# Attention sums on TensorE: a tile's two heads taken together, alternating between the lower and the upper 64 columns

## The chip, the cores and the metric

The kernel runs on one core of a Trainium2 chip. The metric is the device time of one execution in microseconds, as a median over runs. A core has TensorE (PE; its weight loads are listed as PEld), VectorE (DVE), ScalarE (ACT), GpSimd (POOL), the queue of SyncE (SP) and 16 DMA engines. TensorE multiplies a stationary operand (here 128 rows by 64 columns) with a moving one (128 rows by 392 columns) and adds the result into PSUM. A stationary operand of 64 columns takes half of the array's columns; its results land in the lower 64 partitions of PSUM or in the upper 64. A 32-bit product is carried out as two passes, so each instruction below leaves two records of a weight load and two of a matmul.

## The reference, cut to what matters

The program is four graph layers on 3125 nodes with 128 features and 100000 edges. The change is in the second, which is two attention layers of 4 heads with 32 features each:

```python
h = (x @ W).reshape(n, H, C)
a_src = jnp.einsum('nhc,hc->nh', h, att_src)
a_dst = jnp.einsum('nhc,hc->nh', h, att_dst)
e = jax.nn.leaky_relu(a_src[src] + a_dst[dst], NEG_SLOPE)
m = jax.ops.segment_max(e, dst, num_segments=n)
ex = jnp.exp(e - m[dst])
denom = jax.ops.segment_sum(ex, dst, num_segments=n)
alpha = ex / denom[dst]
out = jax.ops.segment_sum(alpha[:, :, None] * h[src], dst, num_segments=n)
```

## The kernel before

The edges are held as a dense matrix of counts (how many edges lead from source s to destination d), so the sums over edges become products: for one head, out[c, d] = sum over s of h[s, c] x count[s, d] x exp(...). `gat_sums` (L1465 and on) does this once for each of the two attention layers.

The sources lie in NT = 25 tiles of 128 partitions. The destinations are cut in two halves of 1568 columns (`HALF`), the heads in two groups of two. This gives 4 parts; a part is 25 tiles x 2 heads = 50 units (`UNITS`), so a layer has 200 units and both have 400. Unit n works on part `i`, tile `t` and head `k`; `kk` is 0 or 1, the head's place in its group, and `u` is its number in the part. For each unit:

- VectorE's `peak(n)` (L1598) writes the scores to z, which has four buffers (they print as `h` and `acc`);
- ScalarE takes the exponential in place (L1561);
- VectorE multiplies it with the counts into p (L1637, the *weighing*) and raises `weighed`. p has three buffers, `p[n % 3]`: two lie in one old tile (printed as `acc` or `acc2`), one is called `p`. Ahead of it stands `used >= n - 2`: the products of unit n - 3, which read this buffer, must be over;
- TensorE multiplies hw (64 columns: 32 features and 32 ones, which sum the weights) with p in four pieces of 392 columns (L1703) and raises `used`. Head 0 goes to the lower 64 partitions of PSUM, head 1 to the upper 64, in the same four banks.

VectorE issues `peak(n + 2)` ahead of the weighing of unit n. Nothing else orders the engines but these semaphores; each engine runs its instructions in program order.

Beside this each part is prepared and finished in small portions, hung on certain units. For the next part TensorE makes eight *lifts* (L1674 and L1675, four full-width matmuls each) after units 24, 26, ... 38, ScalarE copies them (`lay`, L1528). For the part before, ScalarE copies the sums out of PSUM (`keep`, L1534), TensorE transposes them after units 4, 5 and 6 (`cross`, L1683) and back after 17, 18 and 19 (`go_back`, L1692), and VectorE divides them and adds the bias. After the last unit of the layer the same is done with nothing beside it; this is the *tail*.

Of the kernel before, what the change touches and what calls it, by code (L numbers as in the profile page):

```python
# [15 lines left out]
NT = -(-N_NODES // P)  # L16
# [18 lines left out]
HEADS, HC = 4, 32  # L35
# [1166 lines left out]
PIECE = HALF // 4  # L1202
# [262 lines left out]
def gat_sums(nc, m, hw, a_src, b_row, top, att_rep, hwT):  # L1465
# [3 lines left out]
    pieces = [slice(q * PIECE, (q + 1) * PIECE) for q in range(4)]  # L1469
    acc, acc2, h_ = (r.rearrange("p t f -> p (t f)") for r in (m.acc[:, :, :], m.acc2[:, :, :], m.h[:, :, :]))  # L1470
    with phase(nc) as (sb, ps, sem, block_):
# [8 lines left out]
        p = [acc2[:, 0:HALF], acc2[:, HALF:2 * HALF], sb("p", [P, HALF])[:, :]]  # L1480
        saved = sb("saved", [P, HALF])[:, :]
        body = saved[:, 0:BLOCKS * 2 * HC]
        psum = ps("sums", [P, 8, 512])
        peaked, exped, weighed, used = (sem(n) for n in ("peaked", "exped", "weighed", "used"))
# [6 lines left out]
        def banks(i):  # L1491

            return i % 2 * 4
# [10 lines left out]
        def of_unit(n):  # L1504

            i, u = n // UNITS, n % UNITS
            h, g = parts[i]
            return i, h, u // 2, 2 * g + u % 2, u % 2

        @block.sync  # L1510
        def _(sp):
            for n in range(len(parts) * NT):
                h = parts[n // NT][0]
                if n >= 2:
                    sp.wait_ge(weighed, 2 * (n - 1))
                sp.dma_start(count[:, n % 2, :], m.ac_dram[n % NT][:, 1, h * HALF:(h + 1) * HALF]).then_inc(count_in[n % 2], 16)
# [141 lines left out]
        @block.tensor  # L1658
        def _(pe):
            def lift(j, r):  # L1660

                h, g = parts[j]
                kk, kind, pair = r // 4, r % 4 // 2, r % 2
                pe.wait_ge(diag_made, 2 * j + kk + 1)
                if r >= 2:
                    pe.wait_ge(laid, 16 * j + 2 * (r - 1))
                elif j >= 2:
                    pe.wait_ge(put, j - 1)
                from0 = h * HALF % P
                tops = (diag, shared)[kk][:, :, :].rearrange("p b n -> p (b n)")  # L1670
                for q in (2 * pair, 2 * pair + 1):
                    out = psum[:, banks(j) + r % 2 * 2 + q % 2, 0:PIECE]
                    at0 = h * HALF + q * PIECE
                    nc.tensor.matmul(out, att_rep[:, 2 - kind, 2 * g + kk, :], hwT[:, at0:at0 + PIECE], start=True, stop=False)  # L1674
                    last = nc.tensor.matmul(out, minus[:, :], tops[:, from0 + q * PIECE:from0 + (q + 1) * PIECE], start=False, stop=True)  # L1675
                last.then_inc(lifted, 1)

            def cross(i, bs):

                pe.wait_ge(kept, 4 * (i + 1))  # L1680
                for b in bs:
                    w = min(P, HALF - b * P)
                    last = nc.tensor.transpose(psum[0:w, banks(i) + b // 4, b % 4 * P:(b % 4 + 1) * P], saved[:, b * P:b * P + w], m.ident[:, :])  # L1683
                if bs[-1] == BLOCKS - 1:
                    last.then_inc(across, 1)

            def go_back(i, bs):

                pe.wait_ge(curved, i + 1)
                for b in bs:  # L1690
                    w = min(P, HALF - b * P)
                    last = nc.tensor.transpose(psum[0:2 * HC, banks(i) + b // 4, b % 4 * P:b % 4 * P + w], y[0:w, b * 2 * HC:(b + 1) * 2 * HC], m.ident[0:w, 0:w])  # L1692
                if bs[-1] == BLOCKS - 1:
                    last.then_inc(back, 1)

            for r in range(8):
                lift(0, r)
            for n in range(last_unit):
                i, h, t, k, kk = of_unit(n)
                u = n % UNITS  # L1700
                pe.wait_ge(weighed, n + 1)
                for q, piece in enumerate(pieces):
                    last = nc.tensor.matmul(psum[kk * 2 * HC:(kk + 1) * 2 * HC, banks(i) + q, 0:PIECE], hw[:, t, k, :], p[n % 3][:, piece], start=t == 0, stop=t == NT - 1)  # L1703
                last.then_inc(used, 1)
                if i:
                    if u == 4:
                        cross(i - 1, range(0, 5))
                    if u == 5:
                        cross(i - 1, range(5, 9))
                    if u == 6:  # L1710
                        cross(i - 1, range(9, BLOCKS))
                    if u == 17:
                        go_back(i - 1, range(0, 5))
                    if u == 18:
                        go_back(i - 1, range(5, 9))
                    if u == 19:
                        go_back(i - 1, range(9, BLOCKS))
                if i + 1 < len(parts) and 24 <= u < 40 and u % 2 == 0:
                    lift(i + 1, (u - 24) // 2)
            i = len(parts) - 1  # L1720
            cross(i, range(BLOCKS))
            go_back(i, range(BLOCKS))
# [214 lines left out]
```

## Time and profile before

| | |
|---|---|
| time, median of 3 runs | 6568.34 us (6564.71 to 6571.1) |
| profiled execution, span | 6569.3 us; nothing lies around it that the page lists, and it stands 1.0 us above the median |
| TensorE matmuls, busy | 4443.9 us (68%) |
| VectorE busy | 3983.6 us (61%) |
| ScalarE busy | 1581.7 us (24%) |
| products of the attention sums (L1703) | 741.7 + 377.5 us |

The shares are means over stages with different limits. The stage of the change has to be read by itself, from 3053 us to 3762 us for the first attention layer and from 4162 us to 4875 us for the second. In the rows, a start and a duration are in microseconds unless they are marked ns, "idle before" is how long the engine did nothing just before, and the arrow names who ended that. PEclk is the granted clock of TensorE, where 1.00 is full speed.

### The profile page before, as it was taken

How to read it: one execution, taken by the hardware profiler on the slowest of the kernel's cores; microseconds unless marked ns; L12 is line 12 of the kernel's file. 1: busy time of each engine (PE TensorE's matmuls, PEld its weight loads, DVE VectorE, ACT ScalarE, POOL GpSimd, SP SyncE). 2: the span in 40 equal slices, each digit the busy share in tenths (PEclk: the TensorE clock that was granted, in tenths of full speed). 3: DMA queues.
4: the chain of work that ended last, by engine and by line, in shares of the span. 5: the costliest groups of instructions: out<-in, count | busy, mean ns of one | idle time of the engine just before them, and what ended most of it. 6: DMA issues, size and time to landing. Idle time of an engine off the chain costs nothing. (4 is left out here: it accounts for less than half of the span.)

```text
span 6569.3 us, 52785 instructions
## 1 busy us (share of the span) xinstructions
PE 4443.9 (68%) x15998; PEld 2526.9 (38%) x15998; DVE 3983.6 (61%) x4424; ACT 1581.7 (24%) x1860; POOL 1580.0 (24%) x1634
## 2 busy tenths in 40 slices
PE   3611202249998998998888799788878887444443
PEld 1100000035554554895333289333334443333333
DVE  6621213879887876888999999899980010111112
ACT  0100000002689301444555410345540003000000
POOL 1677777300000000000000000000000002777776
PEclk9999999999999999557999955899999998555555
DMA  3100101072578316453333366233326656222222
GB/s 59 20 14 11 17 10 19 18 283 69 150 205 238 89 59 213 143 163 104 113 113 113 98 199 177 83 109 113 113 91 257 250 225 182 52 53 53 53 53 57
DMA packets 624212, 729.36 MB, mean 111 GB/s; under 512 B 96362, under 2 KB 556424, under 8 KB 604726
## 3 DMA queue, kind: packets, MB, share of 16 engines
q1 hardware_dynamic: 571812, 669.98, 33.2%
q0 software_dynamic: 52144, 56.00, 3.7%
q8 instruction: 158, 2.59, 0.2%
q14 instruction: 98, 0.79, 0.0%
HBM read 542.42 MB, written 183.38 MB: 110 GB/s over the span
## 5 line engine op out<-in xcount | busy, mean ns | idle before, releaser
L1100 POOL DMA_INDIRECT ring<-rel_dram,rel_pair x806 | 766.3, 951 | 4560.1 <-POOLq L68 4314.9
L898 PE MATMUL total<-to,from 128*128 128x384 f32 x2816 | 938.0, 491 | 33.9 <-issue 28.2
L1703 PE MATMUL sums<-acc,hw 128*64 128x392 f32 x2144 | 741.7, 502 | 137.4 <-DVE acc L1637 137.0
L1180 PE MATMUL total<-ring,onehot 128*128 128x128 f32 x1612 | 415.5, 439 | 584.9 <-DMA ring<-rel_dram,rel_pair 584.3
L517 POOL DMA_INDIRECT cells_dram<-rec,place x742 | 730.6, 985 | 226.0 <-issue 218.4
L898 PEld LDWEIGHTS total<-to,from 128*128 128x128 f32 x2816 | 522.9, 190 | 449.3 <-issue 121.7
L1135 DVE TENSOR_SCALAR onehot<-iota,loc_pair 128x128 f32<-128x128 f32 x806 | 183.6, 291 | 811.9 <-PE total L1180 811.9
L706 PE MATMUL alike<-right,left 18*128 18x512 bf16 x352 | 174.2, 616 | 733.6 <-DVE top L666 630.7
L1180 PEld LDWEIGHTS total<-ring,onehot 128*128 128x128 f32 x1612 | 357.3, 324 | 643.0 <-issue 642.9
L1703 PEld LDWEIGHTS sums<-acc,hw 128*64 128x64 f32 x2144 | 268.4, 137 | 577.1 <-issue 304.0
L1703 PE MATMUL sums<-p,hw 128*64 128x392 f32 x1056 | 377.5, 500 | 62.7 <-DVE p L1637 62.5
L1561 ACT ACTIVATE acc<-acc,a_src 128x1568 f32<-128x1568 f32 x200 | 320.5, 1602 | 352.2 <-DVE acc L1598 352.2
L1561 ACT ACTIVATE h<-h,a_src 128x1568 f32<-128x1568 f32 x200 | 320.4, 1602 | 351.9 <-DVE h L1598 351.9
L1768 PE MATMUL total<-strip,xl 128*128 128x512 f32 (+1 forms) x1050 | 403.6, 547 | 1.6 <-ACT xl L1775 1.6
L1598 DVE SCALAR_TENSOR_TENSOR h<-steep,a_src,flat 128x1568 f32<-128x1568 f32 x200 | 367.7, 1838 | 40.8 <-ACT steep L1528 40.8
L1450 DVE CUSTOM_DVE_ANT_0 acc<-row,mask 128x3136 f32<-128x3136 f32 x100 | 342.2, 3422 | 68.6 <-ACT mask L1380 59.4
L1598 DVE SCALAR_TENSOR_TENSOR acc<-steep,a_src,flat 128x1568 f32<-128x1568 f32 x200 | 367.5, 1837 | 0.0
L706 PEld LDWEIGHTS alike<-right,left 18*128 18x128 bf16 x352 | 27.5, 110 | 874.7 <-DVE top L666 729.2
L636 DVE CAST lo_i<-rows 128x128 int32<-128x128 f32 x11 | 3.2, 294 | 589.6 <-DMA rows<-cells_dram 589.4
L834 ACT ACTIVATE stage<-total 128x768 f32<-128x768 f32 x313 | 251.0, 802 | 452.5 <-PE total L898 452.2
L1450 DVE CUSTOM_DVE_ANT_0 dump<-row,mask 128x3136 f32<-128x3136 f32 x100 | 342.1, 3421 | 4.8 <-ACT mask L1380 4.1
L855 DVE TENSOR_TENSOR to<-iota,acc 128x1024 f32<-128x1024 f32 x176 | 215.6, 1225 | 146.3 <-PE total L898 146.1
(346 smaller groups left out, 5991.4 us busy)
## 6 DMA issues: line engine op xcount, KB each, us to landing
strip<-ac_dram SPq DMA_DIRECT2D x100, 1600.0 KB, 6.5
count<-ac_dram SPq DMA_DIRECT2D x200, 784.0 KB, 4.2
ac_dram<-stage SPq DMA_DIRECT2D x625, 192.0 KB, 2.5
lo_row<-lo_dram SPq DMA_DIRECT2D x44, 1024.0 KB, 7.0
h<-ac_dram SPq DMA_DIRECT2D x26, 1600.0 KB, 8.3
acc<-ac_dram SPq DMA_DIRECT2D x24, 1600.0 KB, 8.2
rel_dram<-rows SPq DMA_DIRECT2D x25, 1024.0 KB, 5.4
mask_dram<-mask SPq DMA_DIRECT2D x25, 800.0 KB, 5.2
```

The costliest lines, as they stand in the source:

```text
L517: pool.indirect_dma_start(m.cells_dram[:, :], bass.IndirectOffsetOnAxis(ap=m.place[:, j:j + 1], axis=0), m.rec[:, j, :], None).then_inc(mo ...
L706: last = nc.tensor.matmul(out, left[:, :], right[q % 2][:, at0:at0 + 512], start=True, stop=True, skip_group_check=True)
L834: nc.scalar.activation(stage[:, i % STAGES, 0:n, :, :].rearrange("p c k d -> p c (k d)"), spots[:, spot:spot + n, 0:WIDTH], ACT.Copy).then ...
L855: v.tensor_tensor(to[:, b, :, 1, :], mid(m.iota[:, :], BB), bc(m.ends_col[:, 1, cols], P), ALU.is_equal).then_inc(marked, 1)
L898: nc.tensor.matmul(spots[:, at(spot), 0:WIDTH].rearrange("p o n -> p (o n)"), from_[:, n % RING, u, :], to[:, n % RING, u, :, :].rearrange ...
L1100: pool.indirect_dma_start(ring[:, j % SLOTS, :], None, m.rel_dram[:, :], bass.IndirectOffsetOnAxis(ap=m.rel_pair[:, j:j + 1], axis=0)).the ...
L1180: last = nc.tensor.matmul(total[:, at(col, D)], onehot[:, j % U, :], ring[:, j % SLOTS, :], start=False, stop=False, skip_group_check=True)
L1450: v.tensor_tensor_reduce(dump[i % 2][:, 0:2 * HALF], row[:, k, 0:2 * HALF], mask[T % MASKS][:, 0:2 * HALF], 1.0, -BIG, ALU.add, ALU.max, t ...
L1561: nc.scalar.activation(z[n % 4], z[n % 4], ACT.Exp, bias=a_src[:, 1, t, k:k + 1]).then_inc(exped, 1)
L1598: v.scalar_tensor_tensor(z[n % 4], steep[:, i % 2, kk, :], a_src[:, 0, t, k:k + 1], flat[:, i % 2, kk, :], ALU.add, ALU.max).then_inc(peak ...
L1703: last = nc.tensor.matmul(psum[kk * 2 * HC:(kk + 1) * 2 * HC, banks(i) + q, 0:PIECE], hw[:, t, k, :], p[n % 3][:, piece], start=t == 0, st ...
L1768: last = nc.tensor.matmul(total[:, cols], xl[:, t, :], into[:, cols], start=t == 0, stop=t == NT - 1)
```

## The change

TensorE's program no longer takes a unit when it is weighed. At an even unit it waits until that unit and the next, the other head of the same tile, are both weighed. It then takes piece 0 of head 0, piece 0 of head 1, piece 1 of head 0, and so on: eight matmuls that alternate between the lower and the upper 64 columns, with `used` raised by 2 after the last. At an odd unit it has no products. What hangs on units (`cross`, `go_back`, `lift`) stays at its unit's place in the loop, and so comes behind the pair.

```diff
             for n in range(last_unit):
                 i, h, t, k, kk = of_unit(n)
                 u = n % UNITS
-                pe.wait_ge(weighed, n + 1)
-                for q, piece in enumerate(pieces):
-                    last = nc.tensor.matmul(psum[kk * 2 * HC:(kk + 1) * 2 * HC, banks(i) + q, 0:PIECE], hw[:, t, k, :], p[n % 3][:, piece], start=t == 0, stop=t == NT - 1)
-                last.then_inc(used, 1)
+                if kk == 0:
+                    pe.wait_ge(weighed, n + 2)
+                    for q, piece in enumerate(pieces):
+                        for k_ in range(2):
+                            last = nc.tensor.matmul(psum[k_ * 2 * HC:(k_ + 1) * 2 * HC, banks(i) + q, 0:PIECE], hw[:, t, k + k_, :], p[(n + k_) % 3][:, piece],
+                                                    start=t == 0, stop=t == NT - 1, skip_group_check=True)
+                    last.then_inc(used, 2)
                 if i:
```

TensorE's program before, units 24 to 27 of the first part, with the first two lifts. Each line is an instruction (x3: three like it follow), out<-in with buffer numbers:

```order
L1703 MATMUL sums_36769<-acc2,hw_34194 64x392 [waits weighed_36772]
L1703 MATMUL sums_36769<-acc2,hw_34194 64x392 x3
L1674 MATMUL sums_36769<-hwT_34200,att_rep_34199 128x392 [waits diag_made_36774]
L1675 MATMUL sums_36769<-diag_36764,minus_36763 128x392
L1674 MATMUL sums_36769<-hwT_34200,att_rep_34199 128x392
L1675 MATMUL sums_36769<-diag_36764,minus_36763 128x392
L1703 MATMUL sums_36769<-acc2,hw_34194 64x392 [waits weighed_36772]
L1703 MATMUL sums_36769<-acc2,hw_34194 64x392 x3
L1703 MATMUL sums_36769<-p_36767,hw_34194 64x392 [waits weighed_36772]
L1703 MATMUL sums_36769<-p_36767,hw_34194 64x392 x3
L1674 MATMUL sums_36769<-hwT_34200,att_rep_34199 128x392 [waits diag_made_36774]
```

The lift stands between the two heads of a tile (units 24 and 25), and every head has a wait of its own.

TensorE's program of the change at the same place, from unit 24 on (units 24 and 25 both read buffers in `acc2`, units 26 and 27 one in `p` and one in `acc2`):

```order
L1705 MATMUL sums_36769<-acc2,hw_34194 64x392 [waits weighed_36772]
L1705 MATMUL sums_36769<-acc2,hw_34194 64x392 x7
L1674 MATMUL sums_36769<-hwT_34200,att_rep_34199 128x392 [waits diag_made_36774]
L1675 MATMUL sums_36769<-diag_36764,minus_36763 128x392
L1674 MATMUL sums_36769<-hwT_34200,att_rep_34199 128x392
L1675 MATMUL sums_36769<-diag_36764,minus_36763 128x392
L1705 MATMUL sums_36769<-p_36767,hw_34194 64x392 [waits weighed_36772]
L1705 MATMUL sums_36769<-acc2,hw_34194 64x392
L1705 MATMUL sums_36769<-p_36767,hw_34194 64x392
L1705 MATMUL sums_36769<-acc2,hw_34194 64x392
L1705 MATMUL sums_36769<-p_36767,hw_34194 64x392
L1705 MATMUL sums_36769<-acc2,hw_34194 64x392
```

The lift has moved behind both heads, one wait stands ahead of eight products, and the products of the two heads alternate. The order on the other engines is the same.

## Rows read from the trace of the kernel before

**Rows 1.** Costliest groups of the page, and one line's instructions (ns min/median/max, first and last start).

```profile
L1598 DVE SCALAR_TENSOR_TENSOR h<-steep,a_src,flat 128x1568 f32<-128x1568 f32 x200 | 367.7, 1838 | 40.8 <-ACT steep L1528 40.8
L1561 ACT ACTIVATE acc<-acc,a_src 128x1568 f32<-128x1568 f32 x200 | 320.5, 1602 | 352.2 <-DVE acc L1598 352.2
L1703 PE MATMUL sums<-p,hw 128*64 128x392 f32 x1056 | 377.5, 500 | 62.7 <-DVE p L1637 62.5
...
L1703 PE MATMUL sums<-acc,hw x2144: 492/492/916, 3053.1 to 4870.5; 128*64 128x392 f32 x195
```

**Rows 2.** Busy time of each engine in stretches of 100 us.

```profile
core 0: us, PE busy (x) PEld busy (x) DVE busy (x) ACT busy (x) POOL busy (x), PEclk, DMA share, GB/s
3400.00:3500.00 100.00, 82.16 (x249) 30.55 (x247) 100.00 (x61) 48.64 (x35) 0.00 (x0) 1.00 0.36 113
```

**Rows 3.** Timeline of VectorE, two tiles' steady work (start, duration).

```profile
3305.58 1.78 DVE L1637 SCALAR_TENSOR_TENSOR p<-acc,count 128x1568 f32<-128x1568 f32 x1
3307.28 1.84 DVE L1598 SCALAR_TENSOR_TENSOR acc<-steep,a_src,flat 128x1568 f32<-128x1568 f32 x1
3309.05 1.78 DVE L1637 SCALAR_TENSOR_TENSOR acc<-h,count 128x1568 f32<-128x1568 f32 x1
3310.75 1.84 DVE L1598 SCALAR_TENSOR_TENSOR acc<-steep,a_src,flat 128x1568 f32<-128x1568 f32 x1
3312.51 1.78 DVE L1637 SCALAR_TENSOR_TENSOR acc<-h,count 128x1568 f32<-128x1568 f32 x1
```

**Rows 4.** Timeline of TensorE, the same stretch; each row is one unit.

```profile
3307.42 2.85 PE L1703 MATMUL sums<-p,hw 128*64 128x392 f32 x8 [0.62 <-DVE p L1637]
3310.88 2.85 PE L1703 MATMUL sums<-acc,hw 128*64 128x392 f32 x8 [0.62 <-DVE acc L1637]
```

**Rows 5.** Waits of VectorE, 3050 to 4880 us (total, times, longest).

```profile
DVE h L1598 <- ACT steep L1528: 20.3, 2, 11.7
DVE share L1603 <- PE sums L1683: 12.7, 2, 6.3
```

**Rows 6.** Timeline of TensorE between two lifts.

```profile
3332.15 1.86 PE L1703 MATMUL sums<-p,hw 128*64 128x392 f32 x5
...
3333.84 0.49 PE L1703 MATMUL sums<-p,hw 128*64 128x392 f32 x1
3333.90 0.49 PE L1703 MATMUL sums<-acc,hw 128*64 128x392 f32 x1
3334.17 0.49 PE L1703 MATMUL sums<-p,hw 128*64 128x392 f32 x1
3334.23 0.49 PE L1703 MATMUL sums<-acc,hw 128*64 128x392 f32 x1
...
3336.30 0.93 PE L1674 MATMUL sums<-hwT,att_rep 128*128 128x392 f32 x2
...
3339.13 1.86 PE L1703 MATMUL sums<-acc,hw 128*64 128x392 f32 x5
```

**Rows 7.** Timeline of TensorE's weight loads between two later lifts.

```profile
3354.46 0.14 PEld L1703 LDWEIGHTS sums<-p,hw 128*64 128x64 f32 x1 [0.19 <-issue]
3354.46 0.19 PEld L1703 LDWEIGHTS sums<-acc,hw 128*64 128x64 f32 x2
```

**Rows 8.** Timeline of all engines, the end of the first attention layer.

```profile
3755.12 3.48 DVE L1637 SCALAR_TENSOR_TENSOR acc<-acc,count 128x1568 f32<-128x1568 f32 x2
...
3757.66 3.84 PE L1703 MATMUL sums<-acc,hw 128*64 128x392 f32 x14
3761.54 0.89 ACT L1534 ACTIVATE saved<-sums 128x392 f32<-128x392 f32 x2 [6.41 <-PE sums L1703]
```

**Rows 9.** Timelines of TensorE and its weight loads behind idle gaps.

```profile
3053.07 7.02 PE L1703 MATMUL sums<-acc,hw 128*64 128x392 f32 x16 [6.32 <-DVE acc L1637]
...
3053.78 0.23 PEld L1703 LDWEIGHTS sums<-acc,hw 128*64 128x64 f32 x1 [0.42 <-issue]
3054.44 0.23 PEld L1703 LDWEIGHTS sums<-acc,hw 128*64 128x64 f32 x1 [0.42 <-issue]
...
4589.77 4.54 PE L1703 MATMUL sums<-p,hw 128*64 128x392 f32 x8 [1.86 <-DVE p L1637]
```

**Rows 10.** Busy time and granted clock in stretches, columns as in group 2.

```profile
3053.00:3058.00 5.00, 4.92 (x11) 2.16 (x12) 5.00 (x4) 2.17 (x2) 0.00 (x0) 0.50 0.11 15
3058.00:3075.00 17.00, 14.53 (x44) 5.26 (x42) 17.00 (x11) 8.01 (x5) 0.00 (x0) 1.00 0.40 138
...
4590.90:4594.20 3.30, 3.30 (x6) 0.90 (x4) 3.30 (x3) 1.60 (x1) 0.00 (x0) 0.53 0.56 219
...
5600.00:6500.00 900.00, 371.88 (x1435) 319.74 (x1434) 167.31 (x718) 0.00 (x0) 681.59 (x718) 0.50 0.21 53
```

## Prediction

> **What bounds the kernel now.** I read the page's groups first, then the busy table of the stretch that the change touches, then its timelines engine by engine, and last who waited for whom. The changed line makes the attention sums of the two attention layers; its first record starts at 3053.1 us and its last at 4870.5 us [rows 1]. These are 2144 + 1056 = 3200 records, two passes for each of 400 units x 4 pieces, and the idle time in front of them ends on VectorE's weighing [rows 1]. In the table VectorE is busy in 100.00 of 100.00 us while TensorE is not [rows 2]. The timeline of VectorE shows why: one unit is a peak and a weighing, started 1.76 and 1.70 us apart, so 3.46 us a unit with nothing between, and 6.93 us for the two heads of a tile [rows 3]. TensorE works 2.85 us a unit and then waits 0.62 us for the next weighing [rows 4]. In both layers' sums the only waits listed for VectorE on TensorE's sums are the reciprocal's, 12.7 us in 2 cases, which is the tail [rows 5]. So VectorE sets the pace, and TensorE counts only where it makes VectorE wait, or in the tail.
>
> **Does VectorE wait for TensorE after the change?** Nothing is removed: 3200 passes before and after. What moves is when they may start, and what is behind them. p has three buffers; the weighing of unit 2m+1 writes the buffer of unit 2m-2, so it waits until the products of 2m-2 are counted. That unit now starts only with its partner, when 2m-1 is weighed, and is counted only when all 16 passes are done. Queued behind that wait on VectorE are all later peaks, and behind those ScalarE's exponentials. The time allowed: the weighing at 3305.58 releases TensorE at 3307.42 (1.84 us later), and the weighing two units on starts at 3312.51 [rows 3, 4]. So a pair of heads has 5.09 us from its first pass to VectorE's next need, less 0.04 us for the release (last pass over at 3757.66 + 3.84 = 3761.50, ScalarE on at 3761.54 [rows 8]). Before, the first unit of the pair was released a unit earlier and this wait had no part in anything.
>
> **How long 16 alternating passes take.** One unit: 2.85 us, its passes 0.33 us apart, the last one 0.49 us long [rows 1, 4]. Two bounds. Below: both column groups run side by side throughout, so a pair is as long as a unit plus the shift of 0.06 us, 2.91 us. Above: one after another, (2.85 - 0.49) + 8 x 0.33 + 0.49 = 5.49 us. The trace shows side-by-side work already. Where TensorE is late (the stretches with lifts) passes on p and acc start at 3333.84 and 3333.90, then 3334.17 and 3334.23: two passes in one interval of 0.33 us, unslowed [rows 6]. The second head joins when the first has four passes left, so the pair takes 3336.30 - 3332.15 = 4.15 us. In the new order a pass of the other half is never more than two places away, so I take the lower bound, 2.91 us. It leaves 5.09 - 0.04 - 2.91 = 2.14 us: no wait. Even 4.15 us would leave 0.90 us.
> A rule speaks against this. The row shows two weight loads for different halves both starting at 3354.46 while a product runs [rows 7]. The Trainium skill, "TensorE: Matmul & The Clock Gate", section "Part 3: Packing small matmuls — row/col tiling", says that a weight load overlaps running matmuls only where the row group differs, and here both heads use all rows; "TensorEngine Tiling (Array Packing)", section "Key Properties", says that different tiles load and multiply in parallel. By the first the pair would take the upper bound and the sum would be that of the first rival below; by the second the lower one. The rows side with the second.
>
> **Lifts, turns and what is queued behind them.** A lift (8 full-width passes) takes 3339.13 - 3336.30 = 2.83 us [rows 6]. There are 8 in each of three parts, 48 in both layers, each behind a pair now. Pair and lift are 2.91 + 2.83 = 5.74 us of 6.93: hidden. Before, they were 3339.13 - 3332.15 = 6.98 us, 0.05 us more than VectorE's 6.93, and VectorE's waits list none of it [rows 5]. Lifts start up to a unit later; ScalarE's copies of them then end about 2.9 + 2.8 + 0.9 = 6.6 us after the pair's start (0.89 us is what two such copies take in the tail [rows 8]), the exponential behind them takes 1.60 us [rows 1], and VectorE needs it only some 12 us after that start (three units and a peak): hidden. The transposes of the part before are fewer and as well placed. The loads of counts hang on VectorE's counter: unmoved.
>
> **The clock.** This is where I expect a loss. TensorE's work is the same but now comes as 2.91 us in 6.93 us, with 4.0 us idle where there were 0.62 us. At 3053 us, after 6.32 us idle, the passes are 0.65 us apart, granted clock 0.50, the lower level of 1.2 GHz; at 3058 us and after the granted clock is 1.00, the upper level of 2.4 GHz [rows 9, 10]. After an idle gap of 1.86 us before 4589.77 it falls too, to 0.53 of full over the 3.30 us from 4590.90, through which TensorE works [rows 9, 10]. At 5600 to 6500 us, where TensorE's work comes in short bursts between waits for data, it stays at 0.50 [rows 10]. An idle stretch of 4.0 us in each pair lies between the gaps of 1.86 and 6.32 us, so I expect the clock to fall again and again. A pair at the lower level throughout: 0.71 to the second pass [rows 9], 6 x 0.655, the shift of 0.06 and 0.92 for the last (the longest pass [rows 1]) = 5.62 us; 5.62 + 0.04 - 5.09 = 0.57 us that VectorE waits. But a pair with only part of it slow is in time: the slack is 2.14 us and a slow pass costs 0.33 us more, so at least seven of eight pairs of passes must be slow. And a slow pair is 5.6 us of unbroken work, while after 3053.07 the clock was back within 5 us of such work. The price per layer is thus between 0 and 76 pairs without a lift x 0.57 = 43 us, 0 to 87 us in all. I take one pair in ten at full price, 152 x 0.1 x 0.57 = 9 us, a choice near the low end, because the first slow pair warms the next. The Trainium skill, "TensorE: Matmul & The Clock Gate", section "HAM oscillation — how this bites in real kernels", warns of idle gaps between bursts in just this way; the rows at 3053 and 4590 us agree that gaps lower the clock.
>
> **Ends.** The first pair of each layer starts cold at 3056.5 instead of 3053.07 and then has the full price at most: 2 x 0.57 = 1.1 us, already in the choice in part; I add 1. Tail: the last weighing is over at 3755.12 + 3.48 = 3758.60, and the copies start at 3761.54 [rows 8]. After, the last pair starts at 3758.66 and takes 2.91: 3761.6, the same; the pair before it ends 0.5 us earlier, so TensorE is warm. If it were not, 5.62 - 2.91 = 2.7 us a layer.
>
> **Sum.** 0 (VectorE's work) + 0 (lifts) + 9 (clock) + 1 (starts) + 0 (tail) = +10 us on the profiled span of 6569.3 us, which lies 1 us above the median of 6568.34. 6568 + 10 is 6578; as the start's 1 us is partly in the 9, I state 6577 us. About 13 us, 0.2%, is what a measurement of this kernel can tell from no change (the three runs shown spread over 6.4 us).
>
> **Rivals.**
> - *The halves do not overlap in this order* (both now write the same bank at once; before, the second head was two pieces behind in another one, which the rows do not show shared). Then VectorE waits 5.49 + 0.04 - 5.09 = 0.44 us a pair: 200 x 0.44 = 88 us, and a pair comes every 6.93 + 0.44 = 7.37 us. With a lift behind it it comes every 5.42 + 2.83 = 8.25 us, 0.88 more: 48 x 0.88 = 42 us. Sum 130 us, 6698 us. It decides as soon as a pair takes more than 5.05 us. For it: the bank, and the rule above. Against: the passes and loads side by side [rows 6, 7]. Chance 0.14.
> - *The clock stays low through most of the stage.* Overlap as I say, but the pairs are slow often: 13 to 87 us, 6581 to 6655 us. For it: the gap of 4.0 us in every pair, and the stretch at 5600 us. Against: a slow pair leaves only 6.93 - 5.62 = 1.3 us idle. Chance 0.20.
> - *Faster.* If VectorE did lose time behind the lifts before, in a way the waits do not list, 48 x 0.05 = 2.4 us come back, and a tail that overlaps better gives nothing; more than 13 us has no source in the rows. Below 6568 us: 0.06, of which 0.03 beyond 0.2%.
> - *The change does nothing that counts* is my forecast, with its small clock losses, 6568 to 6581 us: chance 0.60.
>
> **How the numbers follow.** The likeliest case gives 6577, its own range 6566 to 6582. To hold 8 in 10 the range needs most of the second rival too, and leaves the first out: 6561 to 6640. Within 0.2%: 0.60 + 0.03; slower: 0.14 + 0.20 = 0.34; faster: 0.03.
>
> **What would show it.** In the changed profile: passes of both halves 0.06 us apart in one interval of 0.33 us, a pair over in 2.9 us where the granted clock is 1.00; idle of 4 us in front of each pair; granted clock below 1.00 on the mean of the stage; VectorE waiting for TensorE's sums at the weighing in a small minority of 200 pairs, 0.6 us at most each; lifts without effect; first copy of the tail 3 us after the last weighing. I am wrong if a warm pair takes over 5 us, if the weighing waits in most pairs, or if the clock never recovers outside the lifts.

## The result: 0.26% slower, and the profile after

The changed kernel takes 6587.41 us (median of 9 runs, 6578.84 to 6590.86) against 6567.98 us before (9 runs), ratio 1.0026, 95% interval 1.0017 to 1.0036, so 11 to 24 us more; the two medians are 19.4 us apart. The profiled execution has a span of 6582.2 us, 12.9 more than before.

The page's groups after. They answer to [rows 1]; the columns are the same:

```profile
L1705 PE MATMUL sums<-acc,hw 128*64 128x392 f32 x2144 | 792.7, 651 | 328.3 <-DVE acc L1637 173.5
...
L1705 PE MATMUL sums<-p,hw 128*64 128x392 f32 x1056 | 530.0, 663 | 167.5 <-DVE acc L1637 167.5
...
L1598 DVE SCALAR_TENSOR_TENSOR h<-steep,a_src,flat 128x1568 f32<-128x1568 f32 x200 | 368.9, 1844 | 42.7 <-ACT steep L1528 42.7
```

The 3200 passes (a pass is one matmul record) are all there. Their mean is 651 to 663 ns instead of 500, and TensorE idles 496 us ahead of them. VectorE's work is what it was.

I measure the stage from the start of a layer's first weighing to the start of the first copy of its tail. These are the two layers before, as stretches of the busy table (us, PE, PEld, DVE, ACT, POOL, granted clock, DMA share, GB/s), which answer to [rows 2]:

```profile
3051.20:3761.50 710.30, 614.42 (x1870) 238.79 (x1870) 707.40 (x416) 352.48 (x271) 0.00 (x0) 1.00 0.35 111
4160.70:4871.00 710.30, 615.05 (x1870) 239.06 (x1870) 707.40 (x416) 351.69 (x270) 0.00 (x0) 0.99 0.35 111
```

And after:

```profile
3047.30:3765.10 717.80, 475.73 (x1870) 177.93 (x1870) 708.20 (x416) 352.03 (x271) 0.00 (x0) 0.82 0.34 110
4166.00:4884.70 718.70, 473.88 (x1870) 177.58 (x1870) 708.42 (x416) 351.38 (x271) 0.00 (x0) 0.82 0.34 110
```

The layers are 7.5 and 8.4 us longer, 15.9 us together. TensorE is busy 474 to 476 us instead of 614 to 615, since two passes now often share their time, and its granted clock is 0.82 instead of 1.00. Outside them the profile after is 3.0 us shorter; where the first layer starts differs by several microseconds between runs (3046.5 to 3058.6 us in the nine profiles). The 3.5 us between 15.9 and the 19.4 of the medians stays unassigned; it lies within the interval.

Who VectorE waits for, in the same stretch as [rows 5] (total, times, longest):

```profile
DVE share L1603 <- PE sums L1683: 16.1, 2, 8.0
DVE acc L1637 <- PE sums L1705: 7.2, 13, 1.3
...
DVE p L1637 <- PE sums L1705: 3.3, 9, 0.4
```

Two rows are new: 22 of 400 weighings wait for TensorE. A pair at the upper level looks like this in TensorE's timeline, against [rows 6], where the second head joined only for the last four passes:

```profile
3124.71 0.54 PE L1705 MATMUL sums<-p,hw 128*64 128x392 f32 x1 [1.97 <-DVE acc L1637]
3124.72 0.54 PE L1705 MATMUL sums<-acc,hw 128*64 128x392 f32 x1
3125.09 0.49 PE L1705 MATMUL sums<-p,hw 128*64 128x392 f32 x1
3125.10 0.49 PE L1705 MATMUL sums<-acc,hw 128*64 128x392 f32 x1
...
3127.07 0.49 PE L1705 MATMUL sums<-p,hw 128*64 128x392 f32 x1
3127.07 0.49 PE L1705 MATMUL sums<-acc,hw 128*64 128x392 f32 x1
3131.64 0.54 PE L1705 MATMUL sums<-acc,hw 128*64 128x392 f32 x1 [4.08 <-DVE p L1637]
```

Sixteen passes are over in 3127.07 + 0.49 - 3124.71 = 2.85 us, both halves within 0.01 us of each other, in the same banks. Then comes an idle gap of 4.08 us. The weight loads of the two halves run side by side too, while passes run:

```profile
3125.09 0.14 PEld L1705 LDWEIGHTS sums<-p,hw 128*64 128x64 f32 x1 [0.18 <-issue]
3125.10 0.14 PEld L1705 LDWEIGHTS sums<-acc,hw 128*64 128x64 f32 x1
```

A pair at the lower level (granted clock 0.51 over its 5.48 us), and the weighing that it makes late (units 42 to 45 of the first layer):

```profile
3202.74 5.48 PE L1705 MATMUL sums<-acc,hw 128*64 128x392 f32 x16 [4.08 <-DVE acc L1637]
3204.36 1.79 DVE L1637 SCALAR_TENSOR_TENSOR p<-h,count 128x1568 f32<-128x1568 f32 x1
...
3206.06 1.85 DVE L1598 SCALAR_TENSOR_TENSOR acc<-steep,a_src,flat 128x1568 f32<-128x1568 f32 x1
...
3208.34 1.79 DVE L1637 SCALAR_TENSOR_TENSOR acc<-h,count 128x1568 f32<-128x1568 f32 x1 [0.44 <-PE sums L1705]
```

The pair ends at 3208.22 and the weighing starts at 3208.34, where VectorE was free at 3207.9. Of the 200 pairs of both layers 77 run wholly at the upper level in 2.85 us; 48 of these are the pairs directly behind a lift. Another 94 take 4.2 to 4.5 us and have both levels in them, and 29 take 5.2 to 5.5 us, at the lower level throughout or nearly so (granted clock 0.50 to 0.54). Every one of the 20 late weighings in the steady part, 0.24 to 0.53 us each, stands behind one of the 29; behind the other 9 VectorE has an instruction for another part in between and so needs the buffer later. These delays sum to 4.4 us in the first layer (9 times) and 5.2 us in the second (11 times).

The rest is at the end of each layer. Weighing 197 of the first layer, before:

```profile
3753.42 1.78 DVE L1637 SCALAR_TENSOR_TENSOR p<-h,count 128x1568 f32<-128x1568 f32 x1
```

The end of the first layer after, which answers to [rows 8] and begins with the same weighing:

```profile
3753.84 1.79 DVE L1637 SCALAR_TENSOR_TENSOR p<-h,count 128x1568 f32<-128x1568 f32 x1 [0.44 <-PE sums L1705]
3755.55 1.78 DVE L1637 SCALAR_TENSOR_TENSOR acc<-acc,count 128x1568 f32<-128x1568 f32 x1
3755.69 0.54 PE L1705 MATMUL sums<-acc,hw 128*64 128x392 f32 x1 [1.97 <-DVE p L1637]
...
3758.05 0.49 PE L1705 MATMUL sums<-p,hw 128*64 128x392 f32 x1
3758.66 1.79 DVE L1637 SCALAR_TENSOR_TENSOR acc<-acc,count 128x1568 f32<-128x1568 f32 x1 [1.33 <-PE sums L1705]
3760.51 4.55 PE L1705 MATMUL sums<-acc,hw 128*64 128x392 f32 x16 [1.97 <-DVE acc L1637]
3765.10 1.67 ACT L1534 ACTIVATE saved<-sums 128x392 f32<-128x392 f32 x4 [10.06 <-PE sums L1705]
```

The last weighing (3758.66) waits 1.33 us for the pair before it, though that pair is at full speed; and the last pair takes 4.55 us, behind an idle gap of 1.97 us, with a mean granted clock of 0.62. From weighing 197 to the copies it is 3765.10 - 3753.84 = 11.26 us. Before it was 3761.54 - 3753.42 = 8.12 us: 3.14 us a layer, 6.3 us in all. The sum: 9.6 + 6.3 = 15.9 us.

### The profile page after: what moved, and what is told of

The parts are those of the page before. It is cut to its first block and busy times, and to the rows that moved or that the text cites. A ratio compares the mean times of both kernels' runs of the same rounds, so it can differ in the third digit from the quotient of the medians.

```text
span 6582.2 us, 52785 instructions
## 1 busy us (share of the span) xinstructions
PE 4168.6 (63%) x15998; PEld 2405.9 (37%) x15998; DVE 3984.1 (61%) x4424; ACT 1580.6 (24%) x1860; POOL 1581.0 (24%) x1634
## 5 line engine op out<-in xcount | busy, mean ns | idle before, releaser
L1705 PE MATMUL sums<-acc,hw 128*64 128x392 f32 x2144 | 792.7, 651 | 328.3 <-DVE acc L1637 173.5
L1705 PE MATMUL sums<-p,hw 128*64 128x392 f32 x1056 | 530.0, 663 | 167.5 <-DVE acc L1637 167.5
```

The costliest lines, as they stand in the source:

```text
L1705: last = nc.tensor.matmul(psum[k_ * 2 * HC:(k_ + 1) * 2 * HC, banks(i) + q, 0:PIECE], hw[:, t, k + k_, :], p[(n + k_) % 3][:, piece], star ...
```

## The experiments

Each is compared by the length of the two layers' stages (first weighing to first copy of the tail, from its profile; 710.3 and 710.3 before, 717.8 and 718.7 changed) and by its time against the kernel before.

**In order (e1).** The alternation alone is undone.

```diff
-                    for q, piece in enumerate(pieces):
-                        for k_ in range(2):
+                    for k_ in range(2):
+                        for q, piece in enumerate(pieces):
```

> The changed kernel with one edit: TensorE still waits for both heads of a tile, but takes the four pieces of head 0 and then the four of head 1. Theory A (the alternation is what makes the two halves run side by side from the first pass; the clock is the cost): a warm pair takes 4.15 us as between the lifts before the change, 12 intervals instead of 8, so it has only 0.9 us of slack and more pairs are late where the clock is low; first weighing to first copy of the tail 725 to 750 us a layer against 718.3 us in the changed kernel. Rival (the order inside a pair is worth nothing, joining the heads does it all): 718 us a layer, the same late weighings of 0.5 us.

Measured: 6619.33 us, ratio 1.007 (1.0053 to 1.0087); layers 729.2 and 732.9 us; 34 late weighings, most by 0.91 us, the last of each layer by 2.76. TensorE's timeline:

```profile
3406.51 4.22 PE L1705 MATMUL sums<-acc,hw 128*64 128x392 f32 x16 [2.71 <-DVE acc L1637]
3413.44 1.86 PE L1705 MATMUL sums<-p,hw 128*64 128x392 f32 x5 [2.71 <-DVE acc L1637]
```

A pair takes 4.22 us with 2.71 us idle. The granted clock is 0.95, better than in the changed kernel, and still the kernel is slower: a pair with less slack is late by more and more often. So of the two parts of the change the joining of the heads is what costs, and the alternation gives 25.6 of its 41.5 us back (the stages of both layers, 1462.1 against 1436.5 and 1420.6 us). Theory A holds.

**Kept warm (e2).** Idle products behind each pair without a lift (but for the last pair of a part), into columns that nothing reads.

```diff
                     last.then_inc(used, 2)
+                    if u < 48 and (i + 1 == len(parts) or not 24 <= u < 40):
+                        for r in range(8):
+                            nc.tensor.matmul(psum[:, banks(i) + r % 4, PIECE:512], att_rep[:, 1, k, :], hwT[:, 0:512 - PIECE], start=False, stop=False, skip_group_check=True)
```

> The changed kernel with eight idle products added behind each pair that has no lift (into columns of PSUM that nothing reads, so the result is the same), to keep TensorE at work in the idle stretch. Theory A (late weighings come from the low clock): the granted clock stays near 1.00 in the stage, no late weighing of 0.5 us is left, the last pair of a layer takes 2.9 us; what stays is the wait of 1.3 to 1.4 us ahead of the last weighing. A layer takes 710.3 + 1.4 = 711.7 us, 3 us in all above the kernel before. Rival (VectorE is late because the two halves together hold it up, or by the joined wait itself, whatever the clock): the late weighings stay, 718 us a layer or more.

Measured: 6584.27 us, ratio 1.0015 (1.0006 to 1.0025); layers 713.3 and 713.2 us. The late weighings of about 0.5 us fell from 20 to 6, the wait of the last one stayed (1.41 us), and the last pair is fast again. The granted clock of the first layer:

```profile
3053.80:3767.00 713.20, 541.23 (x3022) 292.61 (x3022) 707.70 (x416) 351.99 (x271) 0.00 (x0) 0.94 0.34 111
```

It rose from 0.82 to 0.94 but not to 1.00, so my figure of 711.7 was 1.5 us short: the filler fills 2.0 us of the gap and leaves about 2 us idle, and the 6 weighings that are still late cost 1.5 us a layer. I expected 3 us above the kernel before; the layers show 5.9, and the times 10. With the clock higher, more work on TensorE makes the stage 5.0 us a layer shorter. That is the clock's share, and VectorE is not slowed by the two halves running together.

**A ring of seven buffers (e3).** The pairs as in the change, but VectorE never needs a buffer of the pair in work.

```diff
-        z = [h_[:, 0:HALF], h_[:, HALF:2 * HALF], acc[:, 0:HALF], acc[:, HALF:2 * HALF]]
-        p = [acc2[:, 0:HALF], acc2[:, HALF:2 * HALF], sb("p", [P, HALF])[:, :]]
+        z = [h_[:, 0:HALF], h_[:, HALF:2 * HALF], acc[:, 0:HALF], acc[:, HALF:2 * HALF], acc2[:, 0:HALF], acc2[:, HALF:2 * HALF], sb("p", [P, HALF])[:, :]]
...
-                if n >= 4:
-                    dve.wait_ge(weighed, n - 3)
+                if n >= 7:
+                    dve.wait_ge(used, n - 6)
...
-                if n >= 3:
-                    dve.wait_ge(used, n - 2)
-                v.scalar_tensor_tensor(p[n % 3], z[n % 4], FLOOR, count[:, n // 2 % 2, :], ALU.min, ALU.mult).then_inc(weighed, 1)
+                v.scalar_tensor_tensor(z[n % 7], z[n % 7], FLOOR, count[:, n // 2 % 2, :], ALU.min, ALU.mult).then_inc(weighed, 1)
```

> The changed kernel, with the seven buffers of z and p made one ring of seven and the weighing done in place, so that VectorE never needs a buffer of the pair that is in work. Theory A (the whole loss is VectorE waiting for a buffer of p, and the slow last pair): the clock falls as in the changed kernel (about 263 us of the 718 at the lower level), but no weighing is late; a layer takes 710.3 us plus 0 to 2.5 us for a last pair that is slow, 0 to 5 us above the kernel before. Rival (the low clock or the joined heads cost elsewhere too, on ScalarE's copies or the lifts): the layer stays above 714 us.

Measured: 6577.72 us, ratio 1.0002 (0.9993 to 1.0012); layers 710.9 and 712.3 us, no late weighing at all, as I had expected. Its first layer and the end of it:

```profile
3051.90:3762.80 710.90, 474.81 (x1870) 178.82 (x1870) 707.39 (x416) 351.93 (x271) 0.00 (x0) 0.82 0.34 111
```

```profile
3755.80 3.49 DVE L1634 SCALAR_TENSOR_TENSOR acc<-acc,count 128x1568 f32<-128x1568 f32 x2
3755.94 4.19 PE L1702 MATMUL sums<-h,hw 128*64 128x392 f32 x16 [2.69 <-DVE h L1634]
3759.97 2.80 PE L1702 MATMUL sums<-acc,hw 128*64 128x392 f32 x16
3762.82 1.67 ACT L1533 ACTIVATE saved<-sums 128x392 f32<-128x392 f32 x4 [7.00 <-PE sums L1702]
```

The clock is as low as in the changed kernel, 0.82, and costs nothing until the end. There the pair before the last is slow (4.19 us here, 5.49 us in the second layer), the last one queues behind it, and the copies start 0.6 and 2.0 us later after weighing 197 than before the change; that is all that the layers are longer. So the low clock hurts through two paths: the buffer that VectorE wants back, and the end of the layer, where the tail waits for the last products. The last two weighings stand back to back again.

**One half (e4).** The same products, but both heads of a tile in one half of the columns, tiles alternating; the heads' sums are mixed, so it computes something else.

```diff
+                            half = k_ if t == NT - 1 else t % 2
-                            last = nc.tensor.matmul(psum[k_ * 2 * HC:(k_ + 1) * 2 * HC, banks(i) + q, 0:PIECE], hw[:, t, k + k_, :], p[(n + k_) % 3][:, piece],
-                                                    start=t == 0, stop=t == NT - 1, skip_group_check=True)
+                            last = nc.tensor.matmul(psum[half * 2 * HC:(half + 1) * 2 * HC, banks(i) + q, 0:PIECE], hw[:, t, k + k_, :], p[(n + k_) % 3][:, piece],
+                                                    start=t < 2 and k_ == 0, stop=t == NT - 1, skip_group_check=True)
```

> The changed kernel, but both heads of a tile go to the same half of the columns (lower for even tiles, upper for odd ones; only the last tile is as before), so the sums of the two heads are mixed and the output is not the reference's; the number and the size of the products are the same. Theory A (passes overlap only between halves): a warm pair takes 5.5 us, 0.44 us too long, every pair is late and those with a lift by 1.3 us: +65 us a layer, +130 us in all, 6698 us, with the granted clock near 1.00 since TensorE is idle for 1.9 us a pair only. Rival (the alternation of instructions, not of halves, gives the overlap): 2.9 us a pair and 6585 us.

Measured: 6783.97 us, ratio 1.0319 (1.0302 to 1.0336); layers 818.8 and 819.1 us. TensorE between two lifts:

```profile
3399.82 5.48 PE L1706 MATMUL sums<-acc,hw 128*64 128x392 f32 x16
3405.23 0.93 PE L1674 MATMUL sums<-hwT,att_rep 128*128 128x392 f32 x2
```

The pair takes 5.48 us at full speed and is late by 0.50 us, with a lift by 1.30. So the overlap is between halves of the array. I had 65 us a layer and it is 108.5. The clock still fell (0.93 of full in the first layer), and 19 of the first layer's weighings came 2.2 to 3.0 us late; I had the clock near 1.00.

**The end by unit (e5).** The changed kernel with units 196 to 199 taken one by one.

```diff
-                if kk == 0:
+                if n >= last_unit - 4:
+                    pe.wait_ge(weighed, n + 1)
+                    for q, piece in enumerate(pieces):
+                        last = nc.tensor.matmul(psum[kk * 2 * HC:(kk + 1) * 2 * HC, banks(i) + q, 0:PIECE], hw[:, t, k, :], p[n % 3][:, piece],
+                                                start=t == 0, stop=t == NT - 1, skip_group_check=True)
+                    last.then_inc(used, 1)
+                elif kk == 0:
```

> The changed kernel, but the last four units of each layer (196 to 199) are taken one by one as before the change. Theory A (the end of each layer costs 3.1 us of its own: 1.41 us in which the last weighing waits for the pair 196 and 197, and 1.7 us of a slow last pair): the last weighing does not wait and the copies of the tail start 8.1 us after the start of weighing 197, as before the change; a layer takes 714.5 to 715.5 us, the late weighings of 0.5 us elsewhere stay, 6 us in all less than the changed kernel. Rival (the end is slow because the clock is low there): it stays at 10 to 11.3 us after weighing 197.

Measured: layers 715.4 and 715.8 us, 8.13 us from weighing 197 to the copies in both, and 21 late weighings left elsewhere, one more than in the changed kernel. By its profile it gives back 5.3 us of the changed kernel's 15.9. The time is 6587.18 us, ratio 1.0023 (1.0013 to 1.0033). An interval of 0.1% either way can't tell 5 us, so this gain is shown by the profile alone.

**The joint count alone (e6).** The kernel before, with `used` raised by 2 after the second head only.

```diff
-                last.then_inc(used, 1)
+                if kk == 1:
+                    last.then_inc(used, 2)
```

> The kernel before with one edit: TensorE takes each unit as it is weighed, but raises the count of used units by 2 after the second head of a tile only. It takes the joint count of the change alone, without the joint start. Theory A (the joint count alone costs nothing in the steady part, since a unit is over 2.9 us after its weighing and 5.05 us are allowed; the joint start costs, through the idle gaps and the clock): granted clock 1.00, no late weighing but the last one, 1.3 us a layer, and perhaps the first; a layer takes 711.6 to 712 us. Rival (the joint count is what makes weighings late): late weighings of 0.5 us as in the changed kernel, 716 us a layer or more.

Measured: 6577.92 us, ratio 1.001 (1.0001 to 1.002); layers 712.7 and 712.7 us, one late weighing a layer, the last, by 1.41 us, and 1.0 us in shifts under 0.05 us each, 0.7 us more than I had expected. Granted clock:

```profile
3058.60:3771.30 712.70, 616.22 (x1870) 239.43 (x1870) 708.48 (x416) 352.39 (x271) 0.00 (x0) 0.99 0.34 111
```

So the joint count costs the wait at the end. The small shifts stand at 20 weighings a layer, those of second heads from 29 to 41 of a part, all in the stretches with lifts, most of them about 0.045 us. There TensorE takes 6.98 us for a tile and a lift against VectorE's 6.93 [rows 3, 6], which fits the size. The in-order pairs (e1) show the same shifts; the changed kernel, with its shorter pairs, does not. The late weighings of 0.5 us in the middle need the idle gaps of the joint start too.

**The ring, unit by unit (e7).** The control for e3: the edit of e3 on the kernel before.

> The kernel before (unit by unit) with the ring of seven buffers and weighing in place: the control for the ring with pairs. Theory A (VectorE is the bound and never waited for TensorE before, so more room for it brings nothing): 710.3 us a layer, the time of the kernel before within 0.1%. Rival (the ring itself gains or costs something, in the waits ahead of the peaks or in the exponentials): a layer differs by more than 1 us, and the result for the ring with pairs has to be read against this one.

Measured: 6573.55 us, ratio 1.0004 (0.9994 to 1.0014); layers 710.3 and 710.3 us. More buffers gain nothing where VectorE never waited for one. No version beats the kernel before, and the stage's length with no wait at all, 710.3 us, is VectorE's.

## Why the prediction was partly right

- **VectorE sets the pace.** Right: with seven buffers instead of three, e7 still takes 710.3 us a layer.
- **A pair takes 2.91 us.** Right: 2.85 us, the halves 0.01 us apart rather than 0.06. The bank that both halves share did no harm, and weight loads of both halves ran side by side (3125.09 and 3125.10). The rule of the Trainium skill, "TensorE: Matmul & The Clock Gate", section "Part 3: Packing small matmuls — row/col tiling", that loads overlap only across row groups, did not hold here; "TensorEngine Tiling (Array Packing)", section "Key Properties", did. The first rival fell; its price is e4's, 108.5 us a layer where I had 65, mostly since I left the clock out of it.
- **The allowance of 5.05 us.** Right in the steady part: a pair of 5.48 us makes the weighing late by 0.5 us. I had 5.62 and 0.57; the release took 0.12 us (3208.22 to 3208.34) where I had 0.04.
- **Lifts hidden.** Right: no weighing from 25 to 39 of a part is late in either layer.
- **The clock, 9 us, and the start, 1 us.** Right in kind: 20 late weighings, 9.6 us. That the size fits is luck. I chose one pair in ten of 152, that is 15, without working it out; it was 20. My reason, that a slow pair warms the next, holds only in that none of the 29 slow pairs follows another directly: 19 of the pairs behind them are slow in part, and the clock was at its lower level for (1 - 0.82) / 0.5 x 718 = 258 us of the first layer. What kept the loss small is that of the 123 pairs with the lower level in them, 94 had it only in part and were in time, as the prediction had worked out for such pairs.
- **The rival that the clock stays low.** The time, 6587 us, lies in its range (6581 to 6655), not in the 6568 to 6581 of my forecast. Its mechanism came in part. Of the 152 pairs that do not follow a lift 123 had the lower level in them, but only 29 of these throughout or nearly so, and the lower level held for 258 of 718 us, not for most of the stage. The late weighings, 9.6 us, and the slow last pairs, 3.4 us, make 13 us, where its range of losses begins; the other 2.8 us, the wait of the last weighings, are none of its doing.
- **Tail: "the same".** This is the step that failed. I took the allowance of 5.09 us to hold everywhere. It contains two peaks, and at the end there are none: weighing 198 follows 197 at once, and 199 has 1.7 us where the pair before it needs 2.9. That is 1.41 us a layer at any clock (e2 and e6 have it at 0.94 and 0.99). Then the last pair, which I held to be warm because the pair before it ends 0.5 us earlier, stood behind 1.97 us of idle and took 4.55 us instead of 2.85; the prediction priced this case at 2.7 us a layer and did not count it. Together 6.3 us. Taking the end unit by unit (e5) gave back 2.4 and 2.9 us a layer, since e5 lost 0.7 and 0.3 us to late weighings elsewhere.
- **Numbers.** 6577 was 10 us low. By its ratio the kernel is slower by more than 0.2%, to which I gave 0.34, and not within it, to which I gave 0.63; the interval, from 0.17%, does not quite exclude the other. By the profile 10 us of loss are within that bound and 16 are not, so the term of the tail decided it. The range held the time.

## What to carry to other kernels

Before work is joined into larger portions on an engine with slack, ask which buffers it gives back later, and how long the engine that sets the pace can do without them, in the steady part and again at the end, where other instructions no longer lie between. Overlap of the array's column halves is real, but on an engine off the critical path it only turns into idle time, and idle time into a lower clock. More room in the buffers (e3) hid most of both; nothing here made them pay.

## What the runs showed of the hardware that I had not expected

- TensorE's order of work is not quite its program's: a pass for the other half can start ahead of three earlier ones (e1: even when both heads are ready, the second head's first pass starts at 3414.82, right after the fifth of the first head's eight and ahead of the last three, at 3415.14, 3415.47 and 3415.80; 4.22 us a pair).
- The clock changes level inside one pair: of 200 pairs of the changed kernel's two layers together, 94 did so and took 4.2 to 4.5 us. An idle gap of 4.08 us came before pairs at either level (3131.64 began at the upper, 3202.74 at the lower), while gaps of 2.71 us in e1 left the mean at 0.95.
